# Attention stage: 86 chunks in rounds of six and seven streams, with drain steps, rows turned in the second bank, and stores behind reads

### What is the reference?

```python
def _interact(x, wq, wv, wr):
    b, f, e = x.shape
    d = e // H                                   # H = 8 heads of 8
    q = jnp.einsum('bfe,oe->bfo', x, wq).reshape(b, f, H, d)
    v = jnp.einsum('bfe,oe->bfo', x, wv).reshape(b, f, H, d)
    scores = jnp.einsum('bihd,bjhd->bhij', q, q) / d ** 0.5
    attn = jax.nn.softmax(scores, axis=-1)
    out = jnp.einsum('bhij,bjhd->bihd', attn, v).reshape(b, f, e)
    return jax.nn.relu(out + jnp.einsum('bfe,oe->bfo', x, wr))
...
att = all_input.reshape(b, -1, E)
for i in range(3):
    att = _interact(att, att_wq[i], att_wv[i], att_wr[i])
```

### Which lines change?

The chunks are cut into 12 rounds of six streams and two of seven, 86 in all, so that there are 258 units and 1376 banks; every unit is added. The loops run on behind the last scores, to `steps`, with guards that leave out what is no longer due. A seventh `xt` and a seventh `qr` tile exist. In a round of seven a unit is added four units after its scores. The input rows are turned into bank B of `psP` in place of bank A, and the wait for `x_ready` before the values goes. `o_rows` has three buffers in place of two. On the DMA queue `read_o` of a unit is issued ahead of `store_out` in an iteration, and in rounds of seven one iteration later than its `write_o`.

```diff
+    AHEAD_X = 3
+    CHUNKS = -(-a["dense"].shape[0] // CHUNK)
+    wide = CHUNKS % STREAMS
+    widths = [STREAMS] * ((CHUNKS - wide * (STREAMS + 1)) // STREAMS) + [STREAMS + 1] * wide
+    SLOTS = STREAMS + (1 if wide else 0)
...
-    o_dram = nc.dram_tensor("o_rows", (2, P, HALVES, HF), F32, kind="Internal").ap()
+    o_dram = nc.dram_tensor("o_rows", (3, P, HALVES, HF), F32, kind="Internal").ap()
...
         def pe_turn(pe, s):
...
-                last = nc.tensor.transpose(psP[:, A, g * T:(g + 1) * T], ...
+                last = nc.tensor.transpose(psP[:, B, g * T:(g + 1) * T], ...
...
         def act_take(act, ring):
...
-            nc.scalar.activation(x[ring][:]..., psP[:, A, 0:XN], ACT.Copy) \
+            nc.scalar.activation(x[ring][:]..., psP[:, B, 0:XN], ACT.Copy) \
...
-        units = STEPS * UNITS
-        banks = units * PARTS // HALF
-        added = units - LAG
+        units = len(LAYER)
+        banks = units * PARTS // HALF
+        slots = units + STREAMS - 2
+        steps = -(-PARTS * slots // (2 * HALF)) * 2
+        lag = lambda u: widths[ROUND[u]] - AHEAD_X
+
+        def added(u):
+            return next((k for k in range(max(u - SLOTS, 0), min(u, units)) if k + lag(k) == u), None)
...
             @block.sync
             def _(sp):
-                for u in range(units):
-                    if 0 <= u - 2 < added:
+                for u in range(slots):
+                    if 0 <= u - 2 < units:
                         sp.wait_ge(turned_back, u - 1)
-                        write_o(sp, u % 2)
+                        if u > 2:
+                            sp.wait_ge(o_out, O_OUT * (u - 2))
+                        write_o(sp, (u - 2) % 3)
...
-                    if u >= LAG and is_out(u - LAG):
-                        sp.wait_ge(out_ready, outs(u - LAG))
-                        store_out(sp, ...)
-                    if 0 <= u - 2 < added:
-                        if u > 2:
-                            sp.wait_ge(res_added, u - 2)
-                        sp.wait_ge(o_out, O_OUT * (u - 1))
-                        read_o(sp, u % 2)
+                    k = added(u + 1)
+                    if k is not None:
+                        if k:
+                            sp.wait_ge(res_added, k)
+                        if k == u - 2:
+                            sp.wait_ge(o_out, O_OUT * (k + 1))
+                        read_o(sp, k % 3)
+                    k = added(u)
+                    if k is not None and is_out(k):
+                        sp.wait_ge(out_ready, outs(k))
+                        store_out(sp, ...)
...
             @block.tensor
...
-                for b in range(0, banks, 2):
-                    scores(b)
-                    if b >= 2:
+                for b in range(0, steps, 2):
+                    if b < banks:
+                        scores(b)
+                    if 2 <= b < banks + 2:
                         shift(b - 2)
...
                     if u is not None and u + 1 < units:
                         if u + 2 < units:
                             pe.wait_ge(qr_copied, 2 * (u + 1))
-                        if u + 3 < units and first(u + 3):
-                            pe.wait_ge(x_ready, u + 1)
                         pe_values(pe, (u + 1) % X_RING, layer(u + 1))
...
(vector, gpsimd and scalar loops: the same guards)
```

More of the change, by code:

```diff
@@ L568, in attention_stage @@
     BLOCKS = HALVES * HB // 32
-    UNITS = LAYERS * STREAMS
     E_RING, V_RING, X_RING, Q_RING, RING = 8, 3, 3, 3, 4
     HALF = 3
-    LAG = STREAMS - 3
+    AHEAD_X = 3
+    CHUNKS = -(-a["dense"].shape[0] // CHUNK)
+    wide = CHUNKS % STREAMS
+    widths = [STREAMS] * ((CHUNKS - wide * (STREAMS + 1)) // STREAMS) + [STREAMS + 1] * wide
+    ROUND = [r for r, n in enumerate(widths) for _ in range(LAYERS * n)]
+    STREAM = [s for n in widths for _ in range(LAYERS) for s in range(n)]
+    LAYER = [k for n in widths for k in range(LAYERS) for _ in range(n)]
+    SLOTS = STREAMS + (1 if wide else 0)
     HEADS = HALF * QUADS
@@ L589, in attention_stage @@
         v_sb = sb("v_sb", [T, V_RING, GROUPS, H, 32])
-        xt = [sb(f"xt{s}", [T, G4, 2, E]) for s in range(STREAMS)]
+        xt = [sb(f"xt{s}", [T, G4, 2, E]) for s in range(SLOTS)]
         x = [sb(f"x{s}", [P, G4, PACK, F]) for s in range(X_RING)]
-        qr = [sb(f"qr{s}", [P, PACK, GROUPS, F]) for s in range(STREAMS)]
+        qr = [sb(f"qr{s}", [P, PACK, GROUPS, F]) for s in range(SLOTS)]
         q_bd = [sb(f"q_bd{s}", [P, HALVES, GROUPS, PACK, F]) for s in range(Q_RING)]
@@ L613, in attention_stage @@
         consts_ready = sem("consts_ready")
-        xt_in = [sem(f"xt_in{s}") for s in range(STREAMS)]
+        xt_in = [sem(f"xt_in{s}") for s in range(SLOTS)]
         x_turned = sem("x_turned")
@@ L688, in pe_turn @@
             for g in range(G4):
-                last = nc.tensor.transpose(psP[:, A, g * T:(g + 1) * T], xt[s][:, g, :, :].rearrange("p b e -> p (b e)"),
+                last = nc.tensor.transpose(psP[:, B, g * T:(g + 1) * T], xt[s][:, g, :, :].rearrange("p b e -> p (b e)"),
                                            ident[0:T, 0:T])
@@ L708, in act_take @@
         def act_take(act, ring):
-            nc.scalar.activation(x[ring][:].rearrange("p g s f -> p (g s f)"), psP[:, A, 0:XN], ACT.Copy) \
+            nc.scalar.activation(x[ring][:].rearrange("p g s f -> p (g s f)"), psP[:, B, 0:XN], ACT.Copy) \
               .then_inc(x_ready, 1)
@@ L758, in attention_stage @@
         CONSTS = 6 * 16
+        first_round = lambda s: next(r for r, n in enumerate(widths) if s < n)
+        chunk_row = lambda r, s: (sum(widths[:r]) + s) * CHUNK
         with nc.Block() as block:
@@ L773, in _ @@
                                  q_heads[0][0:32, 0].rearrange("p hf x -> p (hf x)")).then_inc(zeros_stored, 16)
-                for s in range(3, STREAMS):
-                    load_xt(sp, s, s * CHUNK)
+                for s in range(3, SLOTS):
+                    load_xt(sp, s, chunk_row(first_round(s), s))
                 sp.wait_ge(zeros_stored, 16 * Q_RING)
@@ L785, in _ @@
                 for s in range(3):
-                    load_xt(sp, s, STEP + s * CHUNK)
+                    load_xt(sp, s, chunk_row(1, s))
                 for k in range(2):
                     sp.wait_ge(q_in[k], Q_IN)
-                for s in range(STREAMS):
+                for s in range(SLOTS):
                     sp.wait_ge(xt_in[s], XT * (2 if s < 3 else 1))
@@ L842, in attention_stage, with before @@
         clear(sems)
-        stream = lambda u: u % STREAMS
-        layer = lambda u: u // STREAMS % LAYERS
-        step = lambda u: u // UNITS
+        units = len(LAYER)
+        banks = units * PARTS // HALF
+        slots = units + STREAMS - 2
+        steps = -(-PARTS * slots // (2 * HALF)) * 2
+        stream = lambda u: STREAM[u]
+        layer = lambda u: LAYER[u]
         first = lambda u: layer(u) == 0
         is_out = lambda u: layer(u) == LAYERS - 1
-        units = STEPS * UNITS
-        banks = units * PARTS // HALF
-        added = units - LAG
+        lag = lambda u: widths[ROUND[u]] - AHEAD_X
+        def added(u):
+            return next((k for k in range(max(u - SLOTS, 0), min(u, units)) if k + lag(k) == u), None)
+        def before(u):
+            return next((k for k in range(u - 1, -1, -1) if stream(k) == stream(u)), None)
         project_at = lambda u: PARTS * u // HALF // 2 * 2
@@ L861, in at @@
             near = HALF * b // PARTS
-            return next((u for u in range(max(near - 3, 0), near + 2) if when(u) == b and u < units), None)
+            return next((u for u in range(max(near - 3, 0), near + 2) if when(u) == b and u < slots), None)
         def mixed_before(b):
@@ L880, in attention_stage @@
         outs = lambda u: sum(is_out(k) for k in range(u + 1))
-        loads = lambda u: step(u) - (1 if stream(u) < 3 else 0)
+        loads = lambda u: ROUND[u] - first_round(stream(u)) - (1 if stream(u) < 3 else 0)
         with nc.Block() as block:
@@ L894, in _ @@
                     k = u - 3
-                    if k >= 3 and first(k) and step(k) + 1 < STEPS:
+                    if 3 <= k < units and first(k) and ROUND[k] + 1 < len(widths):
                         sp.wait_ge(x_turned, turned(k))
-                        load_xt(sp, stream(k), (step(k) + 1) * STEP + stream(k) * CHUNK)
-                    if u >= LAG and is_out(u - LAG):
-                        sp.wait_ge(out_ready, outs(u - LAG))
-                        store_out(sp, step(u - LAG) * STEP + stream(u - LAG) * CHUNK + BEHIND, outs(u - LAG - 1) % 2)
-                    if 0 <= u - 2 < added:
-                        if u > 2:
-                            sp.wait_ge(res_added, u - 2)
-                        sp.wait_ge(o_out, O_OUT * (u - 1))
-                        read_o(sp, u % 2)
+                        load_xt(sp, stream(k), chunk_row(ROUND[k] + 1, stream(k)))
+                    k = added(u + 1)
```

(79 more changed lines are left out.)

### What does the profiler show before the change?

The page is one execution under the profiler, slowest core; times in us unless marked ns, Lnnn a source line. Parts: engine busy times, 40 slices in busy tenths (PEclk is TensorE's granted clock), DMA queues, the critical chain, the costliest instruction groups (busy, mean ns, idle before and its releaser), DMA issues. The chain is left out here.

```text
span 4352.5 us, 137841 instructions
## 1 busy us (share of the span) xinstructions
PE 4026.9 (93%) x57871; PEld 3470.3 (80%) x57871; DVE 2442.3 (56%) x3353; ACT 2388.0 (55%) x4087; POOL 2290.3 (53%) x2143
## 2 busy tenths in 40 slices
PE   1999999799999999999999999999999996999998
PEld 1888888687877777777787777877777786989998
DVE  2555545366666666666666666666666663333332
ACT  0333333266666666676666666766666663333332
POOL 6777776066666666666666656666666660000000
PEclk7999999899999999999999999999999998999999
DMA  6222222156676666767667676676766655000000
GB/s 214 51 54 45 58 46 43 42 136 141 158 152 149 154 146 155 151 149 160 146 160 150 150 159 143 157 150 149 161 145 155 146 142 184 24 38 32 23 23 1
DMA packets 928549, 505.05 MB, mean 116 GB/s; under 512 B 703861, under 2 KB 876869, under 8 KB 921461
## 3 DMA queue, kind: packets, MB, share of 16 engines
q1 hardware_dynamic: 910980, 470.13, 45.4%
q0 software_dynamic: 13728, 14.08, 2.3%
q10 hardware_dynamic: 3296, 13.12, 0.8%
HBM read 301.54 MB, written 195.53 MB: 114 GB/s over the span
## 5 line engine op out<-in xcount | busy, mean ns | idle before, releaser
L1022 POOL TENSOR_TENSOR m_diag<-m,minus_diag 117x468 fp32r<-117x468 f32 x1440 | 1484.9, 1040 | 1036.9 <-DVE m L985 1014.1
L926 PE MATMUL psS<-q_heads,q_bd 128*117 128x156 f32 x8640 | 1444.8, 302 | 16.7 <-PEq L91 13.2
L926 PEld LDWEIGHTS psS<-q_heads,q_bd 128*117 128x117 f32 x8640 | 1246.1, 180 | 232.6 <-issue 182.7
L985 DVE TENSOR_REDUCE m<-psS 117x12 f32<-117x468 f32 x1440 | 894.1, 631 | 741.5 <-PE psS L926 726.1
L1041 ACT ACTIVATE e_sb<-psS 117x468 f32<-117x468 f32 x1438 | 778.8, 565 | 248.2 <-PE psS L934 232.0
L934 PE MATMUL psS<-m_diag,ones_block 117*117 117x468 f32 x1438 | 691.6, 481 | 65.8 <-POOL m_diag L1022 58.4
L723 ACT ACTIVATE v_sb<-psP,is_sample 117x512 f32<-117x512 f32 x810 | 497.7, 685 | 156.4 <-PE psP L704 153.7
L378 PE MATMUL dnn_ps<-dnn_xT,dnn_w_part 128*128 128x256 f32 (+1 forms) x3840 | 501.4, 292 | 52.9 <-PEq L91 52.9
L954 PEld LDWEIGHTS psO<-e_sb,v_sb 117*32 117x32 f32 x34432 | 406.3, 110 | 178.9 <-issue 174.6
L378 PEld LDWEIGHTS dnn_ps<-dnn_xT,dnn_w_part 128*128 128x128 f32 (+1 forms) x3840 | 484.0, 198 | 69.7 <-issue 53.7
L225 POOL DMA_INDIRECT dnn_x<-in_table,dnn_rows_now x325 | 451.5, 1389 | 153.8 <-issue 96.6
(11 more groups left out here) (68 smaller groups left out, 3236.3 us busy)
## 6 DMA issues: line engine op xcount, KB each, us to landing
q_heads<-q_rows SPq DMA_DIRECT2D x1080, 78.0 KB
o_rows<-o_back SPq DMA_DIRECT2D x267, 312.0 KB, 2.7
q_rows<-qr SPq DMA_DIRECT2D x540, 117.0 KB, 2.6
q_bd<-q_rows SPq DMA_DIRECT2D x810, 78.0 KB
o_dense<-o_rows SPq DMA_DIRECT2D x534, 117.0 KB
xt<-x_rows SPq DMA_DIRECT2D x180, 117.0 KB
att_rows<-x_out SPq DMA_DIRECT2D x174, 117.0 KB
x_rows<-dnn_x SPq DMA_DIRECT2D x16, 1248.0 KB, 4.6
```

What stands on the lines that cost most here:

```text
L926: last = nc.tensor.matmul(psS[0:T, b % RING, j * HC:(j + 1) * HC], q_bd[u % Q_RING][:, hf, g].rearrange("p s f -> p (s f)"), q_heads[u % Q ...
L985: nc.vector.tensor_reduce(m[:, b % RING, :], psS[0:T, b % RING, 0:HALF * HC].rearrange("p (h f) -> p h f", h=HEADS), AX_X, ALU.max).then_i ...
L1022: nc.gpsimd.tensor_tensor(m_diag[:, b % RING], m[:, b % RING, :].unsqueeze(2).to_broadcast([T, HEADS, F]), minus_diag[0:T, :].unsqueeze(1) ...
```

### How long did it take before?

| | before |
|---|---|
| time, median of 3 | 4347.51 us |
| profiled execution, its own time | 4354.3 us |
| its span | 4352.5 us |
| PE busy | 4026.9 us (93%) |
| DVE, ACT, POOL busy | 56%, 55%, 53% |
| mean granted TensorE clock | 0.976 of full |
| units of attention | 270 |

### What did the forecast say?

TensorE was taken to bound the attention stage, so units were priced by its bank rate: 4347.5 - 121.9 (units) - 17 (bank B) + 22 (drain) + 1 (start) = 4231.6 us; predicted 4232, between 4213 and 4252.

### What happened to the run time?

Faster: a run takes 1.2% less time than it did.

| | before | after |
|---|---|---|
| time, median | 4348.57 us (4 runs) | 4294.64 us (4 runs, 4290.73 to 4297.55) |
| ratio | | 0.9875, 95% interval 0.9858 to 0.9892 |
| profiled execution, its own time | 4354.3 us | 4293.08 us |
| its span | 4352.5 us | 4291.3 us |
| PE busy | 93% | 91% |

A forecast was written before the change was run, and what follows sets the result against it.

The forecast's parts named there:

- the place of the store: DMA queue, reads issued ahead of stores: said to concern waits of VectorE, which isn't the bottleneck; counted as nothing.
- a slower end: Rival: the new order on the one DMA queue delays queries' reads 0.5 us a unit, 129 us, about 4360 us; chance 0.02.
- The saved units: Attention stage: 12 units fewer at 10.16 us of TensorE time each, 121.9 us less.
- The second bank: Rows turned in bank B end TensorE's wait for `x` before the values, about 35 us; half counted, 17 us less.
- The drain: End of attention: some 29 us from the last scores to the next stage's load, 22 more than before.
- start: Start of the attention stage: the seventh stream's load costs about 1 us.

### Why was the prediction wrong?

The forecast was 4232 us, between 4213 and 4252; the changed kernel took 4294.6.

**Main cause: the place of the store was counted as nothing, and it costs 49 us.** The prediction said that reads issued ahead of stores concern waits of VectorE, which isn't the bottleneck. It priced TensorE as the bottleneck of every unit and left the DMA queue out. In the iterations that store finished rows, a third of all, that queue is a loop nearly as long as the iteration: in the kernel before such an iteration takes 11.01 us, and 10.24 had passed when the last read of the queries had been issued. The store used to be issued while the queue would have waited for the mixed heads' write to land. Put behind the read, it falls between that read and the reads of the queries, and TensorE waits for the queries: 74.8 us over the stage, 3.2 before. Shown side by side on one chip: with rounds, drain and bank A the same, the kernel took 4309.55 us with the stores ahead of the read and 4358.61 us with them behind. In the traces of these two it is 57 us more between first and last scores (2713.1 against 2655.8) and 17 us back in the drain (32.5 against 49.3).

Of the 57 us, 34 are idle time of TensorE (161.4 against 127.2 us) and 23 are the same 45,919 matmuls taking longer (2551.7 against 2528.6 us). The prediction priced a unit as if a wait cost its own length and no more. In the trace with the store behind, the granted clock falls to its lower level (1.2 GHz) at 18 of TensorE's waits for the queries, for 3 to 7 us each; 76 slices of 1 us are below 0.75 of full, against 21 with the store ahead.

The prediction named a slower end by this very road, queries delayed on the one queue by 0.5 us a unit, with 4360 us, and gave it 2%. The mechanism was right, but for the clock. The size is 57 us spread over 258 units, 0.22 us each, and it did not have to make the kernel slower than before to spoil the forecast; a part of it belonged in the sum.

**The saved units: right in kind, priced well.** 12 units at 10.16 us were to bring 122 us. The trace of before has 10.15 us per unit between first and last scores. With the old order of the queue and bank A, rounds and drain alone gave a ratio of 0.9799 (0.9781 to 0.9817), which is 4261 us on the scale of 4348.6. Rows give 4348.6 - 122 + 1 + 23 + 16 = 4267 us, the 16 being the longer drain of that order. That is within the interval (4253 to 4269). The 16 come from a later trace and were in no forecast.

**The second bank: overrated, a second and smaller step that failed.** Half of the 35 us of TensorE's wait for `x`, 17 us, was credited. The wait did go, to zero. But with the stores ahead of the read, turning in bank B in place of A took the kernel from 4309.55 to 4303.79 us, 6 us with intervals that overlap (0.9781 to 0.9817 and 0.9766 to 0.9804), and the time between first and last scores stayed (2655.8 and 2655.2 us). With bank A TensorE waited 38.7 us for `x`, 9.8 for the queries and 71.7 for `m_diag`; with bank B 0, 34.1 and 75.3. Of the 38.7 us freed, 28 went to other waits, and the matmuls took 7 us longer (2535.9 against 2528.6). With the stores behind the read the two ratios are 0.9915 with bank A and 0.9875 and 0.9895 with bank B, 9 to 17 us; whether that gain is real is not settled, since those were not run side by side.

**The drain: right.** Forecast at 29 us from the last scores to the next load, 22 more than before; the trace has 30.3 us and 22.8 more. What was missed is that the new order of the queue is what keeps it that short: with stores ahead of reads it took 46.5 us.

**The sum.** -122 for the units, +23 drain and +1.5 start make 4251 us for 4348.6. The measured 4294.6 is 44 above that (the profiled executions differ by 61 us where the medians differ by 54, so the traces show 7 less). In the traces the units from first to last scores are 85.5 us shorter, where 12 units at 10.15 are 121.8: 36 us are lost there. Scaled to 258 units, the kernel before is idle on TensorE for 99.0 us and busy for 2519.1 in that stretch; the changed kernel has 129.4 and 2525.0. So 30 of the 36 us are idle time and 6 are slower matmuls. The store's place cost 57 us in the pair above, 34 and 23: the two agree in the idle time and differ mostly in the matmuls. The pair ran on another chip, with bank A, and the second bank or the two rounds of seven may have given something back here; no run parts these. In the rounds of seven the read of the mixed heads no longer waits for that unit's own write, and the seven store iterations of the first of them took 10.04 us on the mean, against 11.16 in rounds of six. With 57 us for the store's place in place of nothing and 6 in place of 17 for the second bank, the forecast's own sum gives 4300 us, 5 above what was measured; since both figures come from another chip, that is a fit and no proof.

**What stays open:** how the store's cost divides between the 1.3 us in which it is issued and the time its packets take on the DMA engines in front of others'. The first is seen in the first query read, issued 0.9 us later. The second is argued from two runs: with the stores last in the iteration the read of the mixed heads came 5.47 us behind their write, where store iterations in the other orders had 3.7 to 4.1 (4430.59 us), and with the stores issued by ScalarE the queue had no issue time for them and the kernel still took 4365.43 us, against 4340.85 for the changed kernel beside it. Open too is why the price of a wait in clock differs so much from run to run. "Nothing may stand in front of the query reads" was too simple a rule, and the run with stores last refuted it. The best variant tried keeps all of the change but the store's place: ratio 0.9785, with 0.9799 and an overlapping interval when the rows are turned in bank A as well.

### What carries over to other kernels?

When one queue issues all DMA of a stage, add up its loop (issues and waits for landings) for each kind of iteration and compare it with the bottleneck engine's time for a unit, before calling any of its order free. A transfer nobody waits for belongs in a gap in which the queue would wait anyway, here between a write and the read that waits for its landing, and not directly in front of that write. A short wait taken from the bottleneck engine is worth only the distance to the next wait of the same unit, and a wait given to TensorE can cost more than its length: look at the granted clock behind it. The drain may want the opposite order from the steady state, and could have its own; no run here tried that.

### What did the runs show of the hardware?

The same kernel before took 4348.57, 4394.56 and 4384.99 us in the three sets of comparisons, 1% apart, while its granted clock stayed at 0.975 to 0.980; the two networks were the same too (740.6 to 742.0 us from the second one's load to the end in the variants' traces, 741.15 in that of before). The attention is the part that differs, and it is the part with a DMA round trip in every unit. For the kernel before this is inferred, since only the first set has a trace of it; the changed kernel has one in two sets, which shows it. From the start to the first scores it took 865.0 and 864.9 us, from the next load to the end 741.2 and 740.7, and from the first to the last scores 2654.4 and 2708.2 us. Of these 54 us, 24 are idle time of TensorE and 30 are slower matmuls (2525.0 and 2554.6 us for the same count).

TensorE's granted clock reacts to single waits of a few us: in the run with bank A and the stores behind the reads it was at its lower level (1.2 GHz) right behind waits of 1.05 to 3.62 us, 18 times in 2713 us. Not every wait of this length brings such a fall: four of 2.2 to 2.5 us in the same stretch did not.

Where transfers are small and many (377,855 of 491,802 packets between 1500 and 3000 us of the kernel before are under 512 B), a store of 234 KB issued directly in front of a 312 KB write went with a read issued 5.47 us behind that write, where it was 3.7 to 4.1 with the store at another place of the iteration and 3.1 without a store; with the store issued by ScalarE close to the write it was 4.7 us on the mean.
